# A graph network on 12,500 nodes and 400,000 edges: its prologue laid out anew

## The diff under test

The setup stage loads `x` a second way, into `xp`, where a partition holds 128 consecutive nodes (one run of 8 KB) and not every 128th row (runs of 64 bytes). It is normalised from there, ahead of the work on `dst`. The old layout of `x`, which later stages add to, is loaded by GpSimd's queue during `edge_lists`, after all the weights, which that queue loads too. The copy of the edge attributes is waited for in the first layer and no longer in the setup. The centring of the weights and the rows made from vectors move, unchanged, to the head of the first layer. In `edge_lists` ScalarE makes the lists; VectorE takes the digits for the one-hots from the index rows as they were loaded, and the stores of a block are issued after the loads of the next. The degree histogram swaps its operands: the high digit (98 columns) is now the weight that is loaded, and the low digit (128 columns) streams, so that the degrees come out with 128 consecutive nodes in a partition, as `xp` has them. The table of senders is stored in the same layout, 16 KB in one run. The branch `paired` is off.

```diff
-        deg = sb("deg", [P, HI])
-        hx = sb("hx", [P, HI, X_DIM])
+        deg = sb("deg", [P, P])
+        xp = sb("xp", [P, P, X_DIM])
+        hx = sb("hx", [P, P, X_DIM])
+        aw_raw = [sb(f"aw_raw{s}", [D, D]) for s in range(STEPS)]
+        late = ctx.enter_context(semaphores(nc, "late_"))
+        s_ld, s_at, s_xl = late("weights_landed"), late("attr_copied"), late("x_by_rows_in")
...
-                    sp.dma_start(x1[:, 0:full, :], x[0:full * P, :].rearrange("(k p) c -> p k c", p=P)).then_inc(s_x, 16)
+                    sp.dma_start(xp[0:96, :, :], x[0:96 * P, :].rearrange("(p q) c -> p q c", q=P)).then_inc(s_x, 16)
                     sp.wait_ge(s_x0, 1)
-                    sp.dma_start(x1[0:N_NODES - full * P, full, :], x[full * P:, :]).then_inc(s_x, 16)
-
-                    def load(t, ap, slow=False):
-                        sp.dma_start(t, ap, allow_slow_non_contiguous=slow).then_inc(s_ld, 16)
-                        n_ld[0] += 1
-
-
...
-                    sp.wait_ge(s_zero, len(zero_list))
...
-                    sp.wait_ge(s_ld, 16 * n_ld[0])
+                    sp.dma_start(xp[96:full, :, :], x[96 * P:full * P, :].rearrange("(p q) c -> p q c", q=P)).then_inc(s_x, 16)
+                    sp.dma_start(xp[full:full + 1, 0:N_NODES - full * P, :], x[full * P:, :].rearrange(
+                        "(p q) c -> p q c", p=1)).then_inc(s_x, 16)
...
+                    act.wait_ge(s_var, 1)
+                    nc.scalar.activation(rinv[:, :], red[:, :], ACT.Sqrt, bias=eps_c[:, 0:1], scale=1.0 / X_DIM).then_inc(s_dev, 1)
...
                     act.dma_start(attr_d[0:N_EDGES, :].rearrange("(p q) c -> p (q c)", p=P),
                                   edge_attr.rearrange("(p q) c -> p (q c)", p=P)).then_inc(s_at, 16)
-                    act.wait_ge(s_var, 1)
-                    nc.scalar.activation(rinv[:, :], red[:, :], ACT.Sqrt, bias=eps_c[:, 0:1], scale=1.0 / X_DIM).then_inc(s_dev, 1)
                     act.wait_ge(s_cp, 80)
-                    act.wait_ge(s_at, 32)
...
+                    v.memset(xp[96:, :, :], 0.0).then_inc(s_x0, 1)
...
+                    dve.wait_ge(s_x, 48)
+                    norm_rows(nc, step, lambda act_part: dve.wait_ge(s_dev, 1), hx[:, :, :], xp[:, :, :], sqx[:, :, :],
+                              red[:, :], rinv[:, :], eps_c, P, s_var)
...
-                    dve.wait_ge(s_ld, 16 * n_ld[0])
-                    for i, name in enumerate(VEC):
-                        step(v.tensor_reduce(wmean[:, i:i + 1], w1[name][:, :], AX_X, ALU.add))
...
+        def load_weights(pool):
+            def load(t, ap, slow=False):
+                pool.dma_start(t, ap, allow_slow_non_contiguous=slow).then_inc(s_ld, 16)
+                n_ld[0] += 1
+
+
+            for what in ("b0", "b1", "g", "beta"):
+                for h in range(2):
+                    for key in ("edge_enc", "node_enc"):
+                        c = vcol(key, what)
...
+            pool.dma_start(x1[:, 0:full, :], x[0:full * P, :].rearrange("(k p) c -> p k c", p=P)).then_inc(s_xl, 16)
+            pool.dma_start(x1[0:N_NODES - full * P, full, :], x[full * P:, :]).then_inc(s_xl, 16)
...
+            @block.gpsimd
+            def _(pool):
+                load_weights(pool)
...
+                def rows(k):
                     at = bass.ds(k, 1)
-
-                    if not (isinstance(k, int) and k == 0):
-                        for waited, value in ((tr_done, k), (local_ok, k), (lists_out, k * 32)):
+                    if later(k):
+                        for waited, value in ((rows_f, k), (digits, k)):
                             sp.wait_ge(waited, value)
                             held(sp, passed)
                     sp.dma_start(srow[:, :], src_d.rearrange("(k t p) -> k t p", p=P, t=P)[at].rearrange(
                         "a t p -> (a t) p")).then_inc(rows_in, 16)
                     sp.dma_start(drow[:, :], dst_d.rearrange("(k t p) -> k t p", p=P, t=P)[at].rearrange(
                         "a t p -> (a t) p")).then_inc(rows_in, 16)
-                    sp.wait_ge(local_ok, k + 1)
+
+                def store(k):
+                    at = bass.ds(k, 1)
+                    sp.wait_ge(lists_ok, k + 1)
                     held(sp, passed)
                     sp.dma_start(local_d.rearrange("(k t p) -> k t p", p=P, t=P)[at].rearrange(
                         "a t p -> (a t) p"), local_bf[:, :]).then_inc(lists_out, 16)
-                    sp.wait_ge(lists_ok, k + 1)
-                    held(sp, passed)
                     sp.dma_start(lists_d.rearrange("r p c -> p r c")[:, bass.ds(k * 16, 16), :],
                                  lists[:, :, :]).then_inc(lists_out, 16)
 
-                body(0)
+                rows(0)
                 with sp.Fori(1, blocks) as k:
-                    body(k)
+                    rows(k)
+                    store(k - 1)
+                store(blocks - 1)
                 sp.wait_ge(lists_out, blocks * 32)
                 held(sp, passed)
+
+            @block.scalar
+            def _(act):
+                def body(k):
+                    act.wait_ge(rows_in, k * 32 + 32)
+                    if later(k):
+                        act.wait_ge(tr_done, k)
+                        act.wait_ge(lists_out, k * 32)
+                    nc.scalar.activation(srow_f[:, :], srow[:, :], ACT.Copy)
+                    nc.scalar.activation(local_f[:, :], drow[:, :], ACT.Identity, bias=minus_base[:, bass.ds(k, 1)]).then_inc(rows_f, 1)
+                    act.wait_ge(rows_f, k + 1)
+                    nc.scalar.activation(local_bf[:, :], local_f[:, :], ACT.Copy)
+                    act.wait_ge(tr_done, k + 1)
+                    nc.scalar.activation(lists[:, :, 0:8], t_ps[:, 0:P].rearrange("p (r j) -> p r j", j=8), ACT.Copy)
+                    nc.scalar.activation(lists[:, :, 8:16].bitcast(F32),
+                                         t_ps[:, P:2 * P].rearrange("p (r j) -> p r j", j=8), ACT.Copy).then_inc(lists_ok, 1)
+
+                blocks = load_count(act, count_sb, "blocks")
+                act.wait_ge(base_ok, 1)
+                body(0)
+                with act.Fori(1, blocks) as k:
+                    body(k)
 
...
+                def one_hot(to, of, n, g):
+                    if paired:
+                        at = of[:, GT * g:GT * g + GT, :]
+                        return v.tensor_tensor(to[:, :].rearrange("p (t a b) -> p t a b", t=GT, b=2),
+                                               row_bf[:, 0:n].rearrange("p (t a b) -> p t a b", t=1, b=2).broadcast_to([P, GT, n // 2, 2]),
+                                               at.rearrange("p t (a b) -> p t a b", a=1).broadcast_to([P, GT, n // 2, 2]), ALU.is_equal)
+                    return v.tensor_tensor(to[:, :].rearrange("p (w t) -> p w t", t=GT), value[:, 0:n, :],
+                                           wide(of[:, :, :].rearrange("p t b -> p (t b)")[:, GT * g:GT * g + GT], n), ALU.is_equal)
+
                 def body(k):
-                    later = not (isinstance(k, int) and k == 0)
                     dve.wait_ge(rows_in, k * 32 + 32)
-                    if later:
-                        dve.wait_ge(lists_out, k * 32)
-                        dve.wait_ge(tr_done, k)
-                    v.tensor_copy(srow_f[:, :], srow[:, :])
-                    v.tensor_tensor(local_f[:, :], drow[:, :], base_f[:, bass.ds(k, 1)].broadcast_to([P, P]),
-                                    ALU.subtract).then_inc(rows_f, 1)
-                    dve.wait_ge(rows_f, k + 1)
-                    v.tensor_copy(local_bf[:, :], local_f[:, :]).then_inc(local_ok, 1)
-                    dve.wait_ge(tr_done, k + 1)
-                    v.tensor_copy(lists[:, :, 0:8], t_ps[:, 0:P].rearrange("p (r j) -> p r j", j=8)).then_inc(idx_ok, 1)
-                    v.tensor_copy(lists[:, :, 8:16].bitcast(F32),
-                                  t_ps[:, P:2 * P].rearrange("p (r j) -> p r j", j=8)).then_inc(lists_ok, 1)
-                    dve.wait_ge(idx_ok, k * 3 + 1)
-                    v.tensor_scalar(s_lo[:, :].rearrange("p (r j) -> p r j", j=8), lists[:, :, 0:8], 127, None,
-                                    ALU.bitwise_and)
-                    v.tensor_scalar(s_hi[:, :].rearrange("p (r j) -> p r j", j=8), lists[:, :, 0:8], 7, None,
-                                    ALU.logical_shift_right).then_inc(idx_ok, 1)
-                    dve.wait_ge(idx_ok, k * 3 + 2)
-                    v.tensor_copy(lo_b[:, :], s_lo[:, :])
-                    v.tensor_copy(hi_b[:, :], s_hi[:, :]).then_inc(idx_ok, 1)
-                    dve.wait_ge(idx_ok, k * 3 + 3)
+                    v.tensor_scalar(s_lo[:, :], srow[:, :], 127, None, ALU.bitwise_and)
+                    v.tensor_scalar(s_hi[:, :], srow[:, :], 7, None, ALU.logical_shift_right).then_inc(digits, 1)
+                    dve.wait_ge(digits, k + 1)
+                    if paired:
```

(143 more changed lines are left out.)

136 lines of the change are left out of this document (32 added, 104 removed).

## The program it belongs to

```python
def _L0_gnn_ref(features, src, dst):            # N_NODES = 12500, 400000 edges, 16 features
    out_deg = jnp.clip(jnp.zeros(n).at[src].add(ones), 1.0, None)
    in_deg = jnp.clip(jnp.zeros(n).at[dst].add(ones), 1.0, None)
    x = features * (out_deg ** (-0.5))[:, None]
    agg = jnp.zeros_like(features).at[dst].add(x[src])
    return agg * (in_deg ** (-0.5))[:, None]

def _L1_gnn_ref(node_feat, edge_feat, senders, receivers, ...):
    n = _ln(_mlp(node_feat, ...)); e = _ln(_mlp(edge_feat, ...))     # D = 64
    for s in range(2):
        ce = jnp.concatenate([e, n[senders], n[receivers]], axis=-1)
        e = e + _ln(_mlp(ce, ...))
        agg = jax.ops.segment_sum(e, receivers, num_segments=num_nodes)
        n = n + _ln(_mlp(jnp.concatenate([n, agg], axis=-1), ...))
    return _mlp(n, ...)

h = jnp.maximum(_layernorm(x), 0.0)
x = x + _L0_gnn_ref(h, src, dst)
h = jnp.maximum(_layernorm(x), 0.0)
x = x + _L1_gnn_ref(h, edge_attr_8, src, dst, ...)
```

## Baseline

| | before |
|---|---|
| time, median of 3 runs | 13235.73 us (13233.63 to 13237.54) |
| profiled execution | 13225.22 us, its span 13223.4 us |
| PE (matmuls) busy | 9301.4 us (70%) |
| GpSimd busy | 8890.2 us (67%) |
| ScalarE busy | 5552.3 us (42%) |
| VectorE busy | 5013.6 us (38%) |
| first operation of the edge lists | 152.4 us |
| first gather of the first layer | 873.7 us |

### One profiled run, no edit

How to read it: one execution, slowest core, us unless ns; L and a number is a source line. 1 busy time by engine, 2 the same in 40 slices (tenths; PEclk the granted TensorE clock), 3 DMA queues, 4 the chain that set the end, 5 groups by cost and what they waited for, 6 DMA issues and landing times. The chain is left out here.

```text
span 13223.4 us, 199201 instructions
## 1 busy us (share of the span) xinstructions
PE 9301.4 (70%) x55238; PEld 7350.4 (56%) x55238; DVE 5013.6 (38%) x10095; ACT 5552.3 (42%) x8589; POOL 8890.2 (67%) x9433
## 2 busy tenths in 40 slices
PE   4877777777777776677667766677666666666667
PEld 3666666666666655555555555554444444444444
DVE  5653333333333333444444444443333333333332
ACT  0014444444444434444444444444444444444444
POOL 0027777777777735777777777773777777777773
PEclk9996767676667667888888888887888888888887
DMA  3012222222222213333344334342333333333331
GB/s 77 10 25 43 43 43 43 44 44 43 43 43 43 43 33 83 96 96 96 96 96 96 96 96 97 96 96 61 70 70 70 70 70 70 70 70 70 70 70 31
DMA packets 1524350, 867.46 MB, mean 66 GB/s; under 512 B 1064819, under 2 KB 1221748, under 8 KB 1523842
## 3 DMA queue, kind: packets, MB, share of 16 engines
q1 hardware_dynamic: 1221426, 588.90, 17.3%
q0 software_dynamic: 301056, 257.50, 12.4%
q10 hardware_dynamic: 1808, 20.32, 0.5%
HBM read 635.63 MB, written 246.07 MB: 67 GB/s over the span
## 5 line engine op out<-in xcount | busy, mean ns | idle before, releaser
L1217 POOL DMA_INDIRECT edge_blk_g<-sender_part,edge_blk_lst x6272 | 5917.8, 944 | 2323.2 <-issue 1910.8
L946 POOL DMA_INDIRECT fl_gx<-sender_x,fl_lst x3136 | 2959.0, 944 | 973.9 <-issue 947.5
L1268 PE MATMUL edge_blk_hps<-ident,edge_blk_g 128*128 128x128 f32 x6272 | 1220.2, 355 | 2548.7 <-DMA edge_blk_g<-sender_part,edge_blk_lst 2548.7
L1268 PEld LDWEIGHTS edge_blk_hps<-ident,edge_blk_g 128*128 128x128 f32 x6272 | 1024.9, 248 | 3200.1 <-DMA edge_blk_g<-sender_part,edge_blk_lst 3200.1
L1283 ACT ACT_TABLE_LOAD x1568 | 2011.7, 1283 | 51.0 <-PEq L73 23.6
L1343 DVE SCALAR_TENSOR_TENSOR agg<-edge_blk_aggps,vecs,agg 64x64 f32 x1568 | 433.2, 276 | 3588.4 <-PE edge_blk_aggps L1233 3456.9
L1298 ACT ACTIVATE edge_blk_h<-edge_blk_hps,vecs 128x512 f32<-128x512 f32 x784 | 538.7, 687 | 2680.6 <-PE edge_blk_hps L1268 2676.2
L1233 PE MATMUL edge_blk_aggps<-edge_blk_ohb,edge_blk_t 128*64 128x64 f32 x12544 | 1328.3, 287 | 6.3 <-DVE agg L1343 6.3
L1233 PEld LDWEIGHTS edge_blk_aggps<-edge_blk_ohb,edge_blk_t 128*64 128x64 f32 x12544 | 1197.8, 196 | 146.4 <-issue 105.8
L1253 PEld LDWEIGHTS edge_blk_yps<-w_edge_blk,edge_blk_h 128*128 128x128 f32 x6272 | 1028.2, 232 | 56.6
L1024 ACT ACT_TABLE_LOAD x784 | 1005.9, 1283 | 29.5 <-PEq L73 15.6
(11 more groups left out here) (240 smaller groups left out, 12112.9 us busy)
## 6 DMA issues: line engine op xcount, KB each, us to landing
edge_blk_e<-edge_state SPq DMA_DIRECT2D x784, 256.0 KB, 2.9
edge_state<-fl_e SPq DMA_DIRECT2D x392, 256.0 KB
edge_blk_g<-sender_part,edge_blk_lst POOLq DMA_INDIRECT x6272
edge_blk_dlb<-local_dst SPq DMA_DIRECT2D x1568, 64.0 KB
edge_state<-edge_blk_new SPq DMA_DIRECT2D x392, 256.0 KB, 3.1
fl_gx<-sender_x,fl_lst POOLq DMA_INDIRECT x3136
edge_blk_win<-receiver_part SPq DMA_DIRECT2D x1568, 16.0 KB
fl_attr<-attr_slots SPq DMA_DIRECT2D x392, 32.0 KB
```

Of the source, the lines that this page charges most:

```text
L946: pool.indirect_dma_start(out=gx[n.b][:, j % TILES, j // TILES, D:], out_offset=None, in_=xg_d, in_offset=bass.IndirectOffsetOnAxis(ap=lst ...
L1217: pool.indirect_dma_start(out=g[n.b][:, i, 64 * c:64 * c + 64], out_offset=None, in_=ps_d, in_offset=bass.IndirectOffsetOnAxis(ap=lst[n.b] ...
L1268: ins = nc.tensor.matmul(h_ps[n.half][:, P * i:P * i + P], g[n.b][:, i, :], ident[:, :], start=False, stop=i == TILES - 1)
```

## Timing with the edit

Run time stayed within half a per cent, up by 0.25%.

The kernel became slower, by 0.25%: 13272.76 us median (13262.13 to 13281.66, 14 runs) against 13237.63 us (13230.52 to 13252.96, 14 runs), a ratio of 1.0025 with a 95% interval of 1.0017 to 1.0033. The profiled execution took 13279.77 us, its span 13278.0 us.

The account below looks back on a forecast made before the run. It expected histogram matmuls, paced by weight loads at 18.0 us a block, to stay just above VectorE's one-hots. Setup 76, store 3 and histogram 200, minus 10 for contention, made 269 us less: 12970 us, range 12915 to 13095.

Parts of the forecast that it names:

- The weight load paces a matmul, so 98 columns for 128 make it 141 ns: Histogram: matmuls fall from 184 to 141 ns, a block takes 19.5 us, 200 us less in all; given 6 in 10.
- the strongest way to slower: Histogram: streaming 128 strided columns costs more than the shorter load saves, 240 ns a matmul, about 13270 us; slower given 0.02.
- The second case of the forecast: Histogram: loaded and streamed columns priced together, swap gives nothing, block 24.4 us, histogram gains only 77 us (13080 us).
- ScalarE makes the lists, so the wait between blocks shrinks from 4.0 to 1.5 us: Histogram: with the lists moved off VectorE, TensorE's wait for them per block falls from 4.0 us to about 1.5.
- Setup ends 95 us sooner: Setup: x lands near 25 us in 8 KB runs, and setup ends near 54 us for 148.95, 95 us sooner.
- 10 us for all contention: Edge lists: attribute copy beside the first list loads, and GpSimd writing descriptors beside VectorE, cost 10 us back.
- The centring costs 19 us again in the first layer: First layer's head: the moved centring delays the first sums by its full 19 us, leaving 76 us net of setup's 95.
- The store of senders in long runs gives 3 us: Store of the senders' table: writing it in long runs saves 3 us more.

## Afterwards

### Why the prediction was wrong

The forecast was 269 us faster, 12970 us; the kernel became 35 us slower. The main cause is the histogram of `edge_lists`: its swapped matmuls took 234 ns each instead of 184, because they stream 128 strided columns where they had streamed 98. That is (234 - 184) ns x 128 matmuls x 25 blocks = 160 us. With the operands put back alone, the kernel took 0.9903 of the time before (0.9887 to 0.9920), where the change as it stands took 1.0025: some 162 us less, and the trace shows the same 162 us at the histogram's end. So all else in the change gained 128 us, and the swap turned that into a loss.

- "The weight load paces a matmul, so 98 columns for 128 make it 141 ns": this step failed. The forecast took 200 us off for the histogram, 138 of them from this ((184 - 141) ns x 128 x 25). It took the operand that is loaded for the one that counts, from two f32 shapes of the first layer that fitted a price for both operands as well, as it said itself. Load and stream run side by side, and the longer sets the pace: before it was the stream (98 columns, 184 ns) over a fast load of 128 (147 ns); afterwards the stream of 128 (234 ns). Widening the loaded operand to 128 columns made the load 148 ns instead of 258 and the matmul no faster (239 ns); streaming 64 columns brought the matmul to 183 ns, the load's own price for 98. The Trainium skill, TensorE: Matmul & The Clock Gate, section Weight-path perf modes, has the fast weight load on only when the number of weights is 128 and the type is not fp32. By that rule, the trace agrees: 147 ns for 128 columns and 258 for 98. It would have warned that the swap could make the load slower.
- What a column costs comes from the step between columns and from the clock. The strided histogram ran at the lower of TensorE's two levels (1.2 GHz), before the change and after it, so the clock has no part in the loss. At that level a streamed column costs 1.83 ns when the columns are 32 bytes apart and 0.83 ns (107 ns a matmul) when they lie side by side. With the columns side by side, and everything else as it was, the kernel took 12932.49 us, 0.9778 of the time before; with 16 bytes between them a matmul stayed at 231 ns. The Trainium skill, SBUF — State Buffer, section Specifications (TRN2), gives lines of 16 bytes, of which two or more accesses must hit one line for full bandwidth. By that rule, the trace agrees: at 16 and at 32 bytes every column is in a line of its own and costs the same, 231 and 234 ns a matmul. A price for any step at all would fit these runs too, since none had a step of 4 or 8 bytes.
- The rival that the forecast named as the strongest way to slower, that streaming 128 strided columns costs more than the shorter load saves, at 240 ns a matmul and about 13270 us, is what happened. It was given 2 in 100. The known price, 184 ns for 98 streamed columns, was read only as a price of the load; divided by both counts it was a choice between two equal readings, and one of them said 240. That its time was met so closely is in part luck: it had 32 us for a block that took 30.39, and a larger gain of the setup than came, and the two errors cancel.
- The second case of the forecast, one price for loaded and streamed columns together, so that the swap gives nothing, would have the kernel 155 us faster (13080 us). The terms given for it add up to 146 at most: with 23.5 us of matmuls and 1.5 us of wait a block is 25.0 us, not 24.4, and then it is 131. That is near what the kernel gained without the swap (128 us); the swap itself, at nothing in this case, cost 160.
- "ScalarE makes the lists, so the wait between blocks shrinks from 4.0 to 1.5 us": right, and more. The wait is gone but for the two transposes, 0.4 us: (4.0 - 0.4) x 25 = 90 us gained. 160 lost and 90 gained make, but for rounding, the 71 us by which the histogram grew.
- "Setup ends 95 us sooner": 90.6 by the last operation (148.95 to 58.34). But the histogram began only 62.3 us sooner, since the window bases took 30.39 us to issue for 2.79, behind the attribute copy that had been waited for in the setup. The forecast had 10 us for all contention; the term was 28. With that copy issued after the bases the histogram began 29.4 us sooner, but then the second block's rows and the store of the first block's lists came late, TensorE stood still for 22.8 us, and only 6.5 us remained. It is a cost that moves about.
- "The centring costs 19 us again in the first layer": right. It runs there from 879.8 to 899.7 us, and the first sums came 19.5 us later after the first gather than before. GpSimd's longest wait for the sums went from 0.3 to 19.9 us. Its gathers take 10 us a round with hardly a pause, so such a wait is not made up for.
- "The store of senders in long runs gives 3 us": wrong. From the store's issue to the next stage's first operation it is 11.8 us for 12.1, and the work before it on 128 columns for 104 takes 1 us more.

In sum, up to the first sums of the first layer: 62.3 us gained by the earlier start of the histogram, 70.9 lost in it, 1.6 lost from its end to the first gather and 19.5 from there to the first sums, together 29.7 us slower; measured were 35.1 by the medians. The profiled pair lies 54.6 us apart (13278.0 to 13223.4). The other 25 us of it come in the later stages, which are the same in both. The three node stages took 19 of them, and in these the mean granted clock was 0.55, 0.72 and 0.65 for 0.57, 0.81 and 0.68. Why is open, and the medians don't show most of it.

### What to carry to other kernels

Before swapping a matmul's operands, find out which of the two paces it: take the interval from one matmul to the next, divide it by each column count, and look at whether the weight loads leave gaps. Compare only intervals of the same level of the clock; an instruction that stands in both stretches, such as the transposes here, tells the level. An interval far above the price of contiguous columns points at the layout of the operands, and mending that is worth more than which one is loaded: the histogram took 759 us with the columns 32 bytes apart and 431 us with them side by side. Work that leaves a stage only because its wait has moved, such as a large copy or a chain of small operations, has to be followed to the next place where something small is awaited.

### What the runs showed of the hardware that was not expected

- A bf16 load of 98 strided columns is slower than one of 128: 258 to 281 ns for 147, at the same level of the clock. Side by side in memory 98 columns load in 208 ns at that level and in 124 ns at the upper one.
- Columns 16 bytes apart cost TensorE as much as 32 bytes (231 and 234 ns for 128 streamed, at the lower level); 2 bytes apart the same 128 columns take 107 ns at that level and 56 at the upper.
- A load and a matmul of the same 128 rows run side by side: with contiguous columns a pair of load (98 columns) and matmul (128 columns) starts every 56 ns, though the load alone is recorded with 124 ns (at the upper level).
- A granted clock of 1.00 doesn't tell that TensorE works at the upper level; one near 0.5 does tell the lower. Stretches of the kernel with columns side by side (start and end, length, busy us of PE, PEld, DVE, ACT and POOL, then the granted clock, DMA share, GB/s):

```profile
98.85:102.80 3.95, 3.82 (x32) 3.46 (x32) 3.94 (x4) 0.56 (x2) 3.95 (x10) 1.00 0.52 90
103.00:109.00 6.00, 3.28 (x48) 2.84 (x48) 6.00 (x7) 0.18 (x1) 6.00 (x14) 1.00 0.09 23
109.30:112.70 3.40, 3.07 (x31) 2.86 (x29) 3.40 (x4) 0.00 (x0) 1.49 (x3) 0.51 0.08 24
```

  The matmuls start 107 ns apart in the first (lower level), 56 in the second (upper level) and 107 again in the third. The strided histogram has 1.00 throughout, with TensorE busy all the time, and yet its transposes take 0.40 and 0.42 us and never 0.28:

```profile
200.00:300.00 100.00, 100.00 (x429) 99.91 (x429) 57.62 (x65) 4.07 (x15) 0.00 (x0) 1.00 0.05 9
```

  It thus ran at the lower level all along, one block of 30 us after another, and so did the kernel before with its 23.6 us of matmuls a block, while with the columns side by side the matmuls were at the upper level after the first 32 (98.85 to 102.8 us). The level is read from durations; what keeps the strided ones at the lower was not tried.
- A large copy between two places in HBM held up four loads of 3.9 KB: they took 30.39 us to issue beside it and 2.86 us without it. Issued later, it ran beside (as did GpSimd's small loads) a store of 128 KB that landed 52 us after its issue (72.26 to 124.5), and TensorE lost 22.8 us to that.
